# A transformer block on one core: the attention gate row spread through HBM, dummy products moved, the last stores split, and the orders of all engines laid out anew

## What was changed

- `gaB` is no longer made by `diagonals` on VectorE, a product with ones on TensorE and a copy on ScalarE. VectorE copies the four gate columns into `gac`; SyncE stores them to a scratch row in HBM and loads this row back to all 128 partitions, by the helper `broadcast` that two other rows used already.
- Six dummy products stand in front of `columns` and four behind it (before: eight behind). Two stand between the two `query_key` steps; the two pairs in front of `z_t("zT", 1, 0)` and `q_keys(1, 0, 0)` are gone.
- Tiles 6 and 7 are stored by two stores of one tile each.
- The lists of steps of all five engines, the order of the loads and the banks are changed. What each other step computes is the same.

```diff
--- before.py
+++ after.py
...
+        gac = sb("gac", [P, B, DC])
...
-        diag = sb("diag", [P, 4, P], scope=attention)
...
+        ga_d = nc.dram_tensor("ga_scratch", [B * DC, P], F32, kind="Internal").ap()
...
+            def spread_attention_gate():
+                broadcast(gac, s_gac, ga_d, d_gas, gaB, d_ga)
+
             def spread_gate():
                 broadcast(gbc, s_gbc, gb_d, d_gbs, gbB, d_gb)
 
-            def store(n):
-                sp.wait_ge(s_out, n + 2)
+            def store(n, count):
+                sp.wait_ge(s_out, n + count)
                 b, i = n // TB, n % TB
-                sp.dma_start(out_v[b, :, i * D:(i + 2) * D],
-                             x[:, n:n + 2, :].rearrange("p i d -> p (i d)")).then_inc(d_out, 16)
+                sp.dma_start(out_v[b, :, i * D:(i + count) * D],
+                             x[:, n:n + count, :].rearrange("p i d -> p (i d)")).then_inc(d_out, 16)
 
             load_x(0, 0)
             load_x(0, 1)
+            load_modulation(1)
             load_query_key()
             load_x(1, 0)
-            load_modulation(1)
+            load_x(1, 1)
+            load_w(0)
             load_out()
-            load_x(1, 1)
+            load_w(1)
             load_value()
-            load_w(0)
-            load_w(1)
             load_w(2)
             load_w(3)
+            spread_attention_gate()
             load_w(4)
+            load_w(5)
             load_modulation(2)
-            load_w(5)
             spread_bias()
             spread_gate()
-            store(0)
-            store(2)
-            store(4)
-            store(6)
-            sp.wait_ge(d_out, 16 * NT // 2)
+            store(0, 2)
+            store(2, 2)
+            store(4, 2)
+            store(6, 1)
+            store(7, 1)
+            sp.wait_ge(d_out, 16 * 5)
...
-            def gate_rows():
-                ps = written(act, "gaB")
-                act.activation(gaB[:, :, :].rearrange("p b d -> p (b d)"), ps[:, :], ACT.Copy).then_inc(s_B, 1)
...
-            def diagonals():
-                for b in range(B):
-                    for oc in range(DC):
-                        last = dve.tensor_scalar(diag[:, b * DC + oc, :], ident[:, :], modc[:, GA, oc, b:b + 1],
-                                                 None, ALU.mult)
-                last.then_inc(s_diag, 1)
+            def attention_gate_row():
+                dve.tensor_copy(gac[:, :, :].rearrange("p b o -> p o b"), modc[:, GA, :, :]).then_inc(s_gac, 1)
...
-                    dve.wait_ge(s_B, 1)
+                    dve.wait_ge(d_ga, 16)
...
+            stats_of(0)
             columns()
-            stats_of(0)
             stats_of(1)
-            bias_columns()
             silu_c()
             normalise(0)
             normalise(1)
             modulation_rows(0)
+            bias_columns()
             modulation(0, SA, CA + 1, s_modA)
+            modulation_rows(1)
+            modulation(1, GA, GA + 1)
+            gate(GA)
+            attention_gate_row()
+            input_hi(0, 0)
+            input_hi(0, 1)
             stats_of(2)
-            input_hi(0, 0)
+            stats_of(3)
             queries_lo(0)
-            modulation_rows(1)
-            stats_of(3)
-            modulation(1, GA, GA + 1)
             queries_lo(1)
+            quantise(0, SUMS)
             key_bias()
-            gate(GA)
+            quantise(0, 0)
             normalise(2)
-            diagonals()
-            input_hi(0, 1)
-            quantise(0, SUMS)
+            quantise(0, 1)
+            quantise(1, SUMS)
+            normalise(3)
+            quantise(0, 2)
+            quantise(1, 0)
             value_weights_lo()
-            quantise(0, 0)
-            quantise(1, SUMS)
+            quantise(0, 3)
             vectors()
-            quantise(0, 1)
+            t_lo(0, 0)
+            quantise(0, 4)
+            t_lo(0, 1)
+            quantise(1, 1)
             bias_row()
-            quantise(1, 0)
-            quantise(0, 2)
-            normalise(3)
-            quantise(0, 3)
+            quantise(1, 2)
...
-            def gate_rows():
-                ps = take("gaB")
-                pe.wait_ge(s_diag, 1)
-                ins = pe.matmul(ps[:, :], ones[:, :], diag[:, :, :].rearrange("p s q -> p (s q)"),
-                                start=True, stop=True)
-                done(ins, "gaB")
...
+            warm(6)
             columns()
-            warm(5)
-            warm(3)
+            warm(4)
             modulation("modA", SA, 4, P)
             z_t("zT", 0, 0)
             modulation_t("modAT", 0, P)
-            query_key(0)
-            query_key(1)
             modulation("modG", GA, 2, P)
-            wo_t()
             z_t("zT", 0, 1)
             modulation_t("modGT", 1, P)
+            query_key(0)
+            warm(2)
+            query_key(1)
             key_bias()
-            value_weights()
-            vectors()
-            gate_rows()
             q_keys(0, 0, 0)
+            wo_t()
+            q_keys(0, 1, 0)
             q_keys(0, 0, 1)
             q_keys(0, 0, 2)
-            q_keys(0, 1, 0)
             q_keys(0, 1, 1)
+            value_weights()
+            z_t("zT", 1, 0)
             q_keys(0, 1, 2)
+            vectors()
+            z_t("zT", 1, 1)
             values(0)
-            warm(2)
-            z_t("zT", 1, 0)
-            z_t("zT", 1, 1)
             values(1)
-            modulation("modB", SB, 3, D)
-            values(2)
             scores(0)
             scores(1)
-            warm(2)
+            values(2)
+            values(3)
+            scores(2)
+            modulation("modB", SB, 3, D)
+            scores(3)
             q_keys(1, 0, 0)
+            values(4)
             q_keys(1, 0, 1)
-            values(3)
-            q_keys(1, 0, 2)
-            values(4)
+            values(5)
             prob_t(0)
-            scores(2)
+            prob_t(1)
             q_keys(1, 1, 0)
...
```

More of the change, by code:

```diff
@@ L68 @@
 _ORDER = [
-    ("cols", 1), ("modA", 2), ("zT", 0, 0, 5), ("modAT", 1), ("A", 0, 4), ("A", 1, 6), ("modG", 7), ("woT", 2),
[15 rows of a table removed]
+    ("cols", 6), ("modA", 4), ("zT", 0, 0, 6), ("modAT", 5), ("modG", 7), ("zT", 0, 1, 4), ("modGT", 1),
[10 rows of a table added]
+    ("gate", 8, 0), ("up", 8, 7), ("gate", 9, 2), ("up", 9, 1), ("gate", 10, 6), ("up", 10, 2), ("gate", 11, 0),
[4 rows of a table added]
 ]
@@ L229, in build @@
         s_vecs = sem("s_vecs")
-        s_diag = sem("s_diag")
-        s_B = sem("s_B")
+        s_gac = sem("s_gac")
+        d_gas = sem("d_gas")
+        d_ga = sem("d_ga")
         s_inv = sem("s_inv")
@@ L450, in _ @@
             rstd_of(3)
+            values_lo(0)
+            values_lo(1)
             input_lo(1, 0)
             input_lo(1, 1)
-            values_lo(0)
-            values_lo(1)
-            add_bias(0)
             values_lo(2)
             values_lo(3)
+            values_lo(4)
+            add_bias(0)
             add_bias(1)
             add_bias(2)
-            values_lo(4)
             add_bias(3)
+            add_bias(4)
+            inverse_deviation2(0)
+            add_bias(5)
             values_lo(5)
-            inverse_deviation2(0)
-            add_bias(4)
-            add_bias(5)
+            inverse_deviation2(1)
             values_lo(6)
-            inverse_deviation2(1)
+            inverse_deviation2(2)
             values_lo(7)
             add_bias(6)
-            inverse_deviation2(2)
             inverse_deviation2(3)
@@ L473, in _ @@
             input_lo(2, 1)
+            add_bias(7)
             inverse_deviation2(4)
-            add_bias(7)
+            accumulate(1)
             inverse_deviation2(5)
-            accumulate(1)
+            accumulate(2)
             inverse_deviation2(6)
-            accumulate(2)
             inverse_deviation2(7)
@@ L633, in _ @@
             input_chunk("zT", 0, 0)
+            input_chunk("zT", 0, 1)
             queries_hi(0)
             queries_hi(1)
+            cast(0)
             wo_copy()
-            input_chunk("zT", 0, 1)
-            cast(0)
+            cast(1)
+            spread_scales(0)
+            t_hi(0, 0)
+            cast(2)
             value_weights_hi()
-            cast(1)
-            cast(2)
-            spread_scales(0)
-            gate_rows()
-            t_hi(0, 0)
+            input_chunk("zT", 1, 0)
             spread_scales(1)
@@ L647, in _ @@
             cast(3)
-            input_chunk("zT", 1, 0)
+            input_hi(1, 0)
+            magnitudes(3, 0)
+            v_hi(0)
+            v_hi(1)
             input_chunk("zT", 1, 1)
-            v_hi(0)
-            input_hi(1, 0)
             input_hi(1, 1)
-            magnitudes(3, 0)
             exponentials(0)
             exponentials(1)
-            v_hi(1)
-            t_hi(1, 0)
+            magnitudes(3, 1)
             v_hi(2)
@@ L660, in _ @@
             v_hi(3)
-            spread_scales(2)
```

(319 more changed lines are left out.)

20 lines of the change are left out of this document (7 added, 13 removed), and 29 rows, old and new, of the table _ORDER.

## What the kernel has to compute

```python
mod = (_silu(L0_c) @ L0_wmod).reshape(L0_c.shape[0], 6, 1, -1)
sa, ca, ga, sb, cb, gb = (mod[:, 0], mod[:, 1], mod[:, 2], mod[:, 3], mod[:, 4], mod[:, 5])
ga = (2 * (ga >= 0) - 1) * jnp.maximum(jnp.abs(ga), 0.25)
gb = (2 * (gb >= 0) - 1) * jnp.maximum(jnp.abs(gb), 0.25)
h = _layernorm(x, axis=-1) * (1 + ca) + sa
x = x + ga * _L0_attn_ref(h, L0_attn_w_qkv, L0_attn_b_qkv, L0_attn_w_out, L0_attn_b_out)
h = _layernorm(x, axis=-1) * (1 + cb) + sb
x = x + gb * _L0_ffn_ref(h, L0_ffn_w_gate_up, L0_ffn_w_proj)
```

## Baseline

| | before |
|---|---|
| time, median of three | 116.35 us |
| the profiled execution's own time | 117.4 us |
| span of the profile | 115.6 us |
| TensorE products (PE) busy | 107.8 us, 93% |
| VectorE (DVE) busy | 95.5 us, 83% |
| ScalarE (ACT) busy | 77.4 us, 67% |
| GpSimd (POOL) busy | 55.0 us, 48% |
| granted TensorE clock | full in all 40 slices |
| `out<-x` stores | 4 of 256 KB, 2.0 us from issue to landing |
| TensorE's first idle time | 4.1 us, for the load of the bias row |
| TensorE's other recorded idle time | 0.3 us, for `z` from VectorE |

### Profiler output for the unedited kernel

One profiled execution on the slowest core, in us unless ns is written; L12 is line 12 of the kernel. 1 busy time (PEld: TensorE's weight loads), 2 busy tenths in 40 slices (PEclk: granted clock), 3 DMA queues, 4 the chain that ended last, 5 costly groups with the idle time before them and its releaser, 6 DMA issues.

```text
span 115.6 us, 2247 instructions
## 1 busy us (share of the span) xinstructions
PE 107.8 (93%) x708; PEld 94.0 (81%) x708; DVE 95.5 (83%) x250; ACT 77.4 (67%) x192; POOL 55.0 (48%) x73
## 2 busy tenths in 40 slices
PE   0599999999999998999999999999999999999980
PEld 0598897878888996989998878787788779999970
DVE  0394899999998999999989999989999868368541
ACT  1401669998699975798699888786997899400000
POOL 6060607009359821897075646934634196934000
PEclk9999999999999999999999999999999999999999
DMA  3899968920130000000000000000000200002222
GB/s 118 291 292 402 410 237 268 297 57 0 24 69 0 6 0 0 0 6 0 3 0 0 3 0 6 0 3 1 0 0 0 91 6 0 0 0 91 99 91 91
DMA packets 5288, 8.55 MB, mean 74 GB/s; under 512 B 1430, under 2 KB 2716, under 8 KB 5276
## 3 DMA queue, kind: packets, MB, share of 16 engines
q1 hardware_dynamic: 4992, 7.87, 20.5%
q10 hardware_dynamic: 284, 0.53, 1.4%
HBM read 7.35 MB, written 1.05 MB: 73 GB/s over the span
## 4 chain that ended last, share of the span: by engine, by line
PE 57%; DVE 1%; issue 0%
PE bank L1411 26%; PE bank L1431 13%; PE bank L1353 11%; PE bank L1399 3%; PE bank L1252 2%; PE bank L1379 2%; PE bank L1420 1%; DVE y L1014 0%; DVE x L1019 0%; PE bank L1273 0%; DVE mv L938 0%
## 5 line engine op out<-in xcount | busy, mean ns | idle before, releaser
L1411 PE MATMUL bank<-hhi,wguT 128*128 128x512 f32 x64 | 26.1, 407 | 0.0
L442 POOL TENSOR_TENSOR acc<-acc,sq 128x512 f32<-128x512 f32 x14 | 18.4, 1316 | 14.8 <-ACT sq L622 14.4
L1411 PE MATMUL bank<-hlo,wguT 128*128 128x512 f32 x64 | 25.2, 394 | 0.0
L436 POOL TENSOR_TENSOR hlo<-h,hhi 128x512 fp32r<-128x512 f32 x6 | 7.6, 1286 | 17.3 <-ACT hhi L530 10.1
L1431 PE MATMUL bank<-wprT,ghi 128*128 128x256 f32 x64 | 15.5, 284 | 0.0
L1431 PE MATMUL bank<-wprT,glo 128*128 128x256 f32 x64 | 15.4, 283 | 0.0
L1411 PEld LDWEIGHTS bank<-hhi,wguT 128*128 128x128 f32 x64 | 12.0, 188 | 3.1 <-ACT sg L610 0.4
L1411 PEld LDWEIGHTS bank<-hlo,wguT 128*128 128x128 f32 x64 | 12.1, 188 | 2.3
L993 DVE TENSOR_TENSOR bank<-bank,sg 128x512 f32<-128x512 f32 x16 | 11.0, 690 | 1.9 <-ACT sg L610 1.6
L1431 PEld LDWEIGHTS bank<-wprT,glo 128*128 128x128 f32 x64 | 12.3, 192 | 0.0
L1431 PEld LDWEIGHTS bank<-wprT,ghi 128*128 128x128 f32 x64 | 12.3, 192 | 0.0
(11 more groups left out here) (138 smaller groups left out, 282.3 us busy)
## 6 DMA issues: line engine op xcount, KB each, us to landing
raw<-in_L_ffn_w_gate_up SPq DMA_DIRECT2D x4, 512.0 KB, 7.9
x<-in_L_attn_hidden_states SPq DMA_DIRECT2D x4, 256.0 KB, 4.8
raw<-in_L_ffn_w_proj SPq DMA_DIRECT2D x2, 512.0 KB, 5.1
out<-x SPq DMA_DIRECT2D x4, 256.0 KB, 2.0
wqkv<-in_L_attn_w_qkv SPq DMA_DIRECT2D x3, 256.0 KB, 5.9
wmod<-in_L_wmod SPq DMA_DIRECT2D x1, 768.0 KB, 7.4
wmod<-in_L_wmod ACTq DMA_DIRECT2D x1, 512.0 KB, 5.7
wmod<-in_L_wmod SPq DMA_DIRECT2D x1, 256.0 KB, 6.2
```

Of the source, the lines that this page charges most:

```text
L436: pool.tensor_tensor(hlo[:, dc, use % B, :], h32[:, dc, :], hhi[:, dc, use % B, :].bitcast(F32), ALU.subtract).then_inc(s_lo[use], 1)
L442: pool.tensor_tensor(acc[:, b, :], acc[:, b, :], sq[:, u % NSQ, :], ALU.add).then_inc(s_acc, 1)
L1411: ins = pe.matmul(ps[:, :], wguT[:, c + (0 if name == "gate" else PR_CHUNKS), dc, t, :], half[:, dc, b, :], start=(dc == 0 and h == 0), st ...
```

## On the chip

Run time went up by 1.5%.

The changed kernel takes 118.27 us (median of four runs, 117.67 to 118.39), against 116.34 us before (116.33 to 116.46). The ratio is 1.0153, with a 95% interval of 1.0117 to 1.0189: slower by about 1.8 us, where 115.1 us was forecast.

The account below looks back on a forecast made before the run. TensorE was taken to set the time, with products running without a break from 18.17 to 112 us. 116.35 - 0.54 - 0.44 - 0.2 - 0.3 = 114.87, with 0.2 us for new waits 115.1 us; range 113.9 to 116.5 us.

Parts of the forecast that it names:

- four of the dummy products behind the small transposes instead of eight: Start of TensorE: fewer dummy products might let the first modulation product start somewhat earlier, counted as 0.2 us saved.
- the strongest way to a slower time: Gate row lands late behind weight loads; first values step holds VectorE and TensorE about 2 us: 117.0 us; slower overall 0.16.
- to land at about 20 us: Gate row, behind 2 MB of weights with two trips, expected about 20 us; first values product done at about 21.
- The split of the last store: End of the kernel: half of about 0.7 us of transfer for one 256 KB store, 0.3 us saved.
- the gate product: TensorE: the product with ones that spreads the gate row, 17.63 to 18.17 us, goes; 0.54 us saved.
- a pair of dummies: TensorE's full stretch: two pairs of dummy products go and one comes between query and key products; 0.44 us saved.
- new waits: New orders of steps may close or open small stalls; 0.2 us added to the forecast.

## Afterwards

### Why the prediction was wrong

The forecast was 115.1 us, faster; measured were 118.27 us, slower by 1.5% (a ratio of 1.0153 to the kernel before).

**The main cause is the half clock at the start, made by the place of the dummy products.** The prediction said that four of the dummy products behind the small transposes instead of eight might let the first modulation product start earlier, and counted 0.2 us of gain. This is the step that failed. That product needs the first part of `wmod`, which in the changed kernel's profile landed at 8.3 us; the shorter row of dummies did not make it start sooner (8.49 us, before 8.29) but left TensorE idle for 2.85 us from 5.64 us on. The clock fell to 1.2 GHz, half, until 14.6 us, and the stretch from the first modulation product to the first queries-times-keys product took 8.22 us, against 5.49 us for the same stretch in an execution of the changed kernel (without the trip) in which the clock was at 2.4 GHz by then. Moving only the dummies in the kernel before took it from 117.33 (on that chip) to 118.54 us, a ratio of 1.0121 (1.0058 to 1.0183), close to the whole change's 1.0153; in its profile the clock did not fall in the gap but was late to rise, with the same effect on the products behind it (the first eight with `wqkv` took 3.42 us instead of 1.93). Putting them back in the changed kernel, with the load of the last part of `wmod` one place forward as before, took its ratio from 1.0153 to 1.0061. The Trainium skill, "TensorE: Matmul & The Clock Gate", Part 1, says that activity releases the throttle and idleness brings it back; the trace of the changed kernel agrees: the records of the first dummies took 244 ns, those behind the transposes 145 ns, and after the gap the records of the modulation products took 63 ns, where they take 36 ns at the full clock.

**The second cause is the trip, and it stands behind the first.** The gate row now goes out to HBM and back through SyncE's queue. The prediction named a late row as the strongest way to a slower time (117.0 us, with VectorE held by it), but expected it to land at about 20 us. It landed at 26.9 us: the store of 2 KB, issued at 14.12, took 7.3 us, and the load back 5.4 us. SyncE issues nothing while it waits for the store, so the last three loads go out at 22 to 23 us instead of 16 to 18, and they are still moving when the bias row is stored, later in the kernel: with the clock as before, that store and its wait took 11.7 us with the trip and 8.4 without, GpSimd waited 3.5 us for the bias row, and TensorE 1.0 us for what stands behind it on VectorE. With dummies as before, the changed kernel has a ratio of 1.0061 with the trip and 0.9976 without it, 1.0 us apart. In the changed kernel's own profile little of this shows: VectorE came to the row 1.0 us after it had landed, and TensorE waited 0.50 us for the last part of `wmod`, about what dropping the product with ones saves (0.54 us). Whether the trip costs more in other executions with a slow start is not settled: without the trip two executions with a mean granted clock of 0.971 took 118.41 and 118.57 us, with it two took 118.16 and 118.38 us, but on a chip on which the kernel before is 0.6 us faster. With the gap filled by more dummies and the trip left in, VectorE waited 3.0 us for the row, TensorE 2.1 us for VectorE, and the ratio rose to 1.0242. In the order of before, the trip alone took the kernel from 116.97 to 128.61 us, 11.6 us more. So each of the two can hide the other. With only the trip taken out, ten runs spread from 115.81 to 119.11 us, with a median of 118.12 us (the kernel before 116.97 us on that chip); with the dummies and the load order as before too, the median was 116.68 us. The Trainium skill, "DMA: Bandwidth & Descriptors", "Rules for kernel authors", says that a non-contiguous last dimension gives one descriptor per element; the traces agree, with 544 more packets under 512 B with the trip than in the same kernel without it (1990, against 1446) for a row of 512 elements.

**What held.** The split of the last store was counted at 0.3 us; the time from the last addition to the end fell from 2.45 to 2.12 us. TensorE's work did get shorter by about what was counted, 0.54 us for the gate product and 0.44 us for a pair of dummies: from the first modulation product to the last product's end the changed kernel takes 104.78 us, and 102.1 without the 2.7 us of the half clock; before it was 103.90, or 103.0 without the half clock of its own start (its modulation records and the four transposes behind them took 1.01 and 0.91 us, against 0.58 and 0.49 at the full clock). The order of steps was given 0.2 us for new waits, and as far as measured it loses nothing: with gate row, dummies and load order as before the ratio is 0.9976 (0.9938 to 1.0014).

**What the prediction did not ask.** It read the 4.58 to 8.29 us that the eight dummy products took as time to save, and did not ask what they do for the products behind them, nor when the load would be there.

**What stays open.** The effects of clock and trip on the changed kernel were taken from runs on different chips, with intervals of about 0.4% each way; the 1.1 us of the dummies and the 1.0 us of the trip are no finer than this, and they are not parts of one sum, as the trip's price was taken with the dummies as before. The load order was put back together with the dummies and has no run of its own. Why the gate row's store issued at 12.00 us, with the gap filled, landed later than that issued at 14.12 was not settled.

### What to carry to other kernels

Before shortening or moving dummy products, find what the first real product behind them waits for: if it is a load, let the dummies last until it lands; the gap of 2.85 us here cost 2.7 us in half clock behind it. But not much longer: with sixteen dummies behind the transposes and a clock that was late to rise, they held that product back until 11.43 us. Don't spread a small row element by element through HBM behind or among large loads, and never with a wait in a queue that has other loads to issue: price such a trip at what it measured here, 7.3 to 10.7 us out and, in the changed kernel, 5.4 us back, and look at what stands behind it in the queue. When the undoing of one part gains nothing, undo the other before acquitting it, as two late chains can hide each other.

### What was not expected of the hardware

The row of the granted clock reads full before the first change that it records, though TensorE may still be at half: in the profile of before the modulation records took 63 ns up to 9.3 us, against 36 ns in the changed kernel with sixteen dummies behind the transposes, with 1.00 in both rows. In the kernel before with the dummies moved it read 1.00 from 8 to 14 us, where the same products took double. The mean granted clock is therefore no measure of this loss: the changed kernel's runs had 0.971, 0.971, 0.984 and 0.998, at 118.16, 118.38, 117.67 and 118.39 us. The time per record is.

Six dummies in front of the transposes and a gap behind do not have one outcome: in the profiled executions the clock rose at about 4 us and fell in a gap of 2.85 us (the changed kernel), rose near the end of the dummies or in the gap of 1.57 us behind them and stayed (115.81 us, without the trip), or rose only near 14 us, behind a gap of 2.03 us (the kernel before with moved dummies). Eight dummies in one piece behind the transposes vary less: without the trip, nine of ten runs lay between 116.15 and 117.19 us, where with six in front and four behind ten runs spread from 115.81 to 119.11 us.

A store of 2 KB in elements of 4 bytes took 8.2 us even at 79 us in the kernel before, with hardly a transfer beside it, and 9.9 to 13.8 us for the bias row in the kernels with the trip.
